# Query and row rings, transposed banks and the place of the normalisation in a three-round graph network

### What is the reference?

```python
h = relu(layernorm(x))
for i in range(3):                       # first layer
    m = h @ weight[i]
    agg = segment_sum(m[src], dst)       # 12,500 edges, zero elsewhere
    gi, gh = agg @ w_ih.T + b_ih, h @ w_hh.T + b_hh
    r, z = sigmoid(gi_r + gh_r), sigmoid(gi_z + gh_z)
    n = tanh(gi_n + r * gh_n)
    h = (1 - z) * n + z * h
x = x + h
h = relu(layernorm(x))                   # second layer
K, V, Q, E = h @ Wk + bk, h @ Wv + bv, h @ Wq + bq, edge_attr @ We + be
s = exp(clip(sum_over_head(K[src] * Q[dst] / sqrt(12) * E), -5, 5))
x = x + segment_sum(V[src] * s, dst) / (segment_sum(s, dst) + 1e-6)
```

### Which lines change?

In the first pass, x_rows has 16 slots instead of 8, the query ring 8 instead of 2, the ring of edge attributes 4 instead of 3; a query slot is released by the comparison instead of the count; ScalarE takes the signs three blocks ahead; GpSimd gathers all 99 source tiles there, with one semaphore for each ring slot, and VectorE takes 72 of their 99 statistics there. In edge1, the lead of the normalisation is 4 units instead of 2, and the destinations' half of it moves to VectorE. In all dense stages, two transposed banks and four h_t buffers; transposes and copies run two units ahead. In all2, all3a and all3b (`deep`) rings have 12 units, and pre_n, n and h_new are one buffer.

```diff
+DEEP_RING = 12
...
         def pool_round1(pool):
-            yield from gather(src_h, x, src_idx, got_x_src)
+            for t, task in enumerate(gather(src_h, x, src_idx, None, [src_got[t // J % RING] for t in range(E_TILES)])):
+                u = t // J
+                if t % J == 0 and u >= RING:
+                    yield lambda u=u: pool.wait_ge(src_got[u % RING], 16 * J * (u // RING))
+                yield task
             yield from gather(dst_h, x, dst_safe, got_x_dst)
...
-        BESIDE_MOMENTS = 7 * E_TILES // 10
-        ASK_RING, E_RING = 2, 3
+        BESIDE_MOMENTS = E_TILES + EDGE_UNITS - RING
+        ASK_RING, E_RING, X_RING = 8, 4, 16
+        STATS_EVERY, STATS_LAG, STATS_BESIDE = 4, 20, 24
...
-            x_rows = sb("x_rows", [P, RING, U * C // P], stack=st)
+            x_rows = sb("x_rows", [P, X_RING, U * C // P], stack=st)
...
                     if u % ASK_EVERY == 2 and u >= 6:
                         v = u // ASK_EVERY - 1
-                        sp.wait_ge(counted, v + 1)
+                        sp.wait_ge(parted, v + 1)
                         load_query(v + ASK_RING)
...
+                    if u % STATS_EVERY == 0 and 0 <= u - STATS_LAG < STATS_EVERY * STATS_BESIDE:
+                        source_stats(dve, (u - STATS_LAG) // STATS_EVERY)
...
+                for v in range(3):
+                    take_sides(v)
                 for v in range(EDGE_UNITS):
-                    act.wait_ge(q_loaded[v % ASK_RING], 32 * (v // ASK_RING + 1))
-                    nc.scalar.activation(side[v % ASK_RING][0:RANK_TILES, :], query[v % ASK_RING][:], ACTF.Sign, bias=tile_bias[:]).then_inc(sided, 1)
-                    if v:
-                        edges_out(v - 1)
-                edges_out(EDGE_UNITS - 1)
+                    edges_out(v)
+                    take_sides(v + 3)
...
+            deep = not edge and not norm
+            R = DEEP_RING if deep else RING
...
-                rz, pre_n, n, diff, h_new = ring("rz", 2 * C), ring("pre_n"), ring("n"), ring("diff"), ring("h_new")
-                h_t = [sb(f"{name}_h_t{k}", [C + 1, U], stack=st) for k in range(2)]
+                rz, n, diff = ring("rz", 2 * C), ring("n"), ring("diff")
+                pre_n, h_new = (n, n) if deep else (ring("pre_n"), ring("h_new"))
+                turns = 1 if edge else 2
+                h_ts = 2 * turns
+                h_t = [sb(f"{name}_h_t{k}", [C + 1, U], stack=st) for k in range(h_ts)]
...
-                NORM_AHEAD = 2 if edge else 4
+                NORM_AHEAD = 4
...
                         elif edge_norm:
-                            pe.wait_ge(normed_act, u + 1)
+                            pe.wait_ge(normed_dve, u + 1)
...
                         if edge:
+                            if edge_norm:
+                                pe.wait_ge(normed_act, u + 1)
...
-                        nxt = ahead(i, k, 1)
-                        if exists(*nxt, units):
+                        nxt = ahead(i, k, turns, R)
+                        if exists(*nxt, units, R):
                             turn_unit(*nxt)
...
+                    def norm_dve_edges(i, k):
+
+                        u = R * i + k
+                        dve.wait_ge(in_loaded[k // 2], IN * (i + 1))
+                        wait(dve, diff_done, u - R + 1)
+                        shift, rstd = (unit_of(edge_moment[:, m, E_TILES:2 * E_TILES], u) for m in (SHIFT, RSTD))
+                        for j in range(J):
+                            last = nc.vector.tensor_scalar(h[:, k, j:j + 1, :], h_in[:, k, j:j + 1, :], rstd[:, j:j + 1], shift[:, j:j + 1],
+                                                           ALU.mult, ALU.add)
+                        last.then_inc(normed_dve, 1)
...
                     def multiply(i, k):
 
-                        u = RING * i + k
+                        u = R * i + k
                         dve.wait_ge(rz_ready, u + 1)
-                        wait(dve, n_ready, u - RING + 1)
+                        if not deep:
+                            wait(dve, n_ready, u - R + 1)
+                        elif k % 2 == 0:
+                            dve.wait_ge(stored[k // 2], OUT * i + 1)
...
-                for n, (rows, got) in enumerate(((src_h, got_x_src), (dst_h, got_x_dst))):
-                    dve.wait_ge(got, ALL_TILES)
-                    for t in range(E_TILES):
-                        last = nc.vector.bn_stats(edge_stats[:, n * E_TILES + t:n * E_TILES + t + 1], rows[:, t:t + 1])
-                    last.then_inc(e_seen, 1)
+                for u in range(STATS_BESIDE, EDGE_UNITS):
+                    source_stats(dve, u)
+                dve.wait_ge(got_x_dst, ALL_TILES)
+                for t in range(E_TILES):
+                    last = nc.vector.bn_stats(edge_stats[:, E_TILES + t:E_TILES + t + 1], dst_h[:, t:t + 1])
+                last.then_inc(e_seen, 1)
```

More of the change, by code:

```diff
@@ L61, in wait, with each_unit @@
     eng.wait_ge(sem, value)
-def each_unit(eng, units, body):
-    whole = units // RING
-    for k in range(min(RING, units)):
+def each_unit(eng, units, body, ring=RING):
+    whole = units // ring
+    for k in range(min(ring, units)):
         body(0, k)
@@ L70, in each_unit, with ahead, width, exists @@
         with eng.Fori(1, whole - 1) as i:
-            for k in range(RING):
+            for k in range(ring):
                 body(i, k)
[L73 to L89, removed]
+    for u in range(max(ring, ring * (whole - 1)), units):
+        body(u // ring, u % ring)
+def ahead(i, k, d, ring=RING):
+    return i + (k + d) // ring, (k + d) % ring
+def width(i, k, units, ring=RING):
+    return 1 if isinstance(i, int) and ring * i + k == units - 1 else 2
+def exists(i, k, units, ring=RING):
+    return not isinstance(i, int) or 0 <= ring * i + k < units
 def build(nc, x, src_col, dst_col, dst_next_col, dst_tile, dst_tile_before, dst_back, dst_back_after, src_tab, rank_tab,
@@ L101, in dense_rows, with rows @@
     def dense_rows(table, first=0):
-        def rows(i, k, w):
-            u = RING * i + k
+        def rows(u, w):
             start = LAST_DENSE_ROW if isinstance(u, int) and first + u == DENSE_UNITS - 1 else (first + u) * U
@@ L163, in build @@
         dst_h = sb("dst_h", [P, E_TILES, C])
-        got_x_src, got_x_dst = sem("got_x_src"), sem("got_x_dst")
+        src_got = [sem(f"src_got{k}") for k in range(RING)]
+        got_x_dst = sem("got_x_dst")
         got_h = [sem(f"got_h{i}") for i in range(ROUNDS - 1)]
@@ L302, in build, with source_stats @@
         MOMENT_STEPS = 6
+        edge_stats = sb("edge_stats", [P, 2 * E_TILES, 6])
+        e_seen = sem("e_seen")
+        def source_stats(dve, u):
+            dve.wait_ge(src_got[u % RING], 16 * J * (u // RING + 1))
+            for t in range(u * J, u * J + J):
+                last = nc.vector.bn_stats(edge_stats[:, t:t + 1], src_h[:, t:t + 1])
+            last.then_inc(e_seen, 1)
         early = ExitStack()
@@ L319, in build @@
         with phase() as st:
-            x_rows = sb("x_rows", [P, RING, U * C // P], stack=st)
+            x_rows = sb("x_rows", [P, X_RING, U * C // P], stack=st)
             x_stats = sb("x_stats", [P, DENSE_UNITS * J, 6], stack=st)
-            x_loaded = [sem(f"x_loaded{k}", st) for k in range(0, RING, 2)]
+            x_loaded = [sem(f"x_loaded{k}", st) for k in range(0, X_RING, 2)]
             x_seen, x_step, x_rooted, x_scaled = (sem(n, st) for n in ("x_seen", "x_step", "x_rooted", "x_scaled"))
@@ L365, in _ @@
                     load_query(v)
+                for u in range(RING, X_RING, 2):
+                    load(u)
                 for u in range(0, DENSE_UNITS, 2):
                     sp.wait_ge(x_seen, min(u + 2, DENSE_UNITS))
-                    load(u + RING)
+                    load(u + X_RING)
                     if u % ASK_EVERY == 2 and u >= 6:
                         v = u // ASK_EVERY - 1
-                        sp.wait_ge(counted, v + 1)
+                        sp.wait_ge(parted, v + 1)
                         load_query(v + ASK_RING)
@@ L387, in project @@
                     pe.wait_ge(e_loaded[v % E_RING], 16 * (v // E_RING + 1))
-                    wait(pe, e_copied, v - 1)
+                    wait(pe, e_copied, v)
                     for j in range(J):
@@ L631, in store @@
                         for dest in h_dests:
-                            sp.dma_start(dest(i, k, w), flat_all(h_new, k, w)).then_inc(stored[k // 2], 16)
-                    for k in range(0, RING, 2):
+                            sp.dma_start(dest(u, w), flat_all(h_new, k, w)).then_inc(stored[k // 2], 16)
+                    for k in range(0, R, 2):
                         load(0, k)
-                    for k in range(0, RING, 2):
+                    for k in range(0, R, 2):
                         load_x(0, k)
@@ L661, in body @@
                             load(i + 1, k)
-                    each_unit(sp, units, body)
```

(37 more changed lines are left out.)

155 lines of the change are left out of this document (74 added, 81 removed).

### What does the profiler show before the change?

The page is one execution under the profiler, slowest core; times in us unless marked ns, Lnnn a source line. Parts: engine busy times, 40 slices in busy tenths (PEclk is TensorE's granted clock), DMA queues, the critical chain, the costliest instruction groups (busy, mean ns, idle before and its releaser), DMA issues. The chain is left out here.

```text
span 2136.7 us, 28079 instructions
## 1 busy us (share of the span) xinstructions
PE 1530.4 (72%) x6458; PEld 1113.8 (52%) x6458; DVE 1404.0 (66%) x3211; ACT 979.6 (46%) x2047; POOL 774.5 (36%) x704
## 2 busy tenths in 40 slices
PE   2454448999933666659899969788399788358885
PEld 1222225666622444436666658666278566247774
DVE  3222247999994333337889957699668699856664
ACT  0111117888833333435666623266333356245552
POOL 4700007773000000007750000188500388577775
PEclk9855558999967777779999989899789899655565
DMA  4644425665412111115654445478546488523220
GB/s 123 156 127 122 122 81 150 176 173 157 142 47 83 67 63 60 59 43 150 176 167 148 147 132 170 135 209 235 141 159 213 153 230 235 159 56 83 64 72 24
DMA packets 218956, 278.20 MB, mean 130 GB/s; under 512 B 27687, under 2 KB 183049, under 8 KB 218879
## 3 DMA queue, kind: packets, MB, share of 16 engines
q1 hardware_dynamic: 188255, 234.49, 35.5%
q0 software_dynamic: 22176, 33.12, 7.1%
q10 hardware_dynamic: 8448, 9.74, 1.5%
HBM read 171.52 MB, written 87.25 MB: 121 GB/s over the span
## 5 line engine op out<-in xcount | busy, mean ns | idle before, releaser
L179 POOL DMA_INDIRECT src_h<-h_table,src_row x198 | 237.5, 1199 | 791.3 <-POOLq L141 731.6
L708 PE MATMUL all_gates<-w_h,all_h_t 97*128 97x288 f32 x1572 | 427.3, 408 | 0.0
L708 PEld LDWEIGHTS all_gates<-w_h,all_h_t 97*128 97x128 f32 x1572 | 279.3, 191 | 56.6
L708 PE MATMUL edge_gates<-w_h,edge_h_t 97*128 97x288 f32 x594 | 225.0, 465 | 0.0
L712 PE MATMUL edge_gates<-w_f,edge_agg_t 97*128 97x288 f32 x594 | 220.3, 457 | 0.0
L768 ACT ACTIVATE all_rz<-all_gates 128x576 f32<-128x576 f32 x262 | 170.4, 650 | 104.1 <-PE all_gates L708 99.3
L768 ACT ACTIVATE edge_rz<-edge_gates 128x576 f32<-128x576 f32 x99 | 64.4, 650 | 301.6 <-PE edge_gates L712 299.0
L179 POOL DMA_INDIRECT src_h<-in_x,src_idx x99 | 98.2, 992 | 263.5 <-POOLq L141 209.3
L179 POOL DMA_INDIRECT dst_h<-x_edge,dst_row_idx x99 | 122.6, 1238 | 183.6 <-POOLq L141 153.7
L812 DVE TENSOR_TENSOR_SCAN edge_agg_t<-edge_goes_on,edge_agg_t,edge_agg_ps 96x384 f32<-96x384 f32 x99 | 99.4, 1004 | 111.7 <-PE edge_agg_ps L692 111.1
L379 PE MATMUL apart<-side,tile_step 102*126 102x384 f32 x66 | 54.1, 924 | 145.8 <-ACT side L535 145.8
(11 more groups left out here) (212 smaller groups left out, 3409.9 us busy)
## 6 DMA issues: line engine op xcount, KB each, us to landing
h_table<-all_h_new SPq DMA_DIRECT2D x130, 288.0 KB, 2.3
x_rows<-in_x SPq DMA_DIRECT2D x65, 288.0 KB
all_h_in<-in_x SPq DMA_DIRECT2D x65, 288.0 KB
all_h_in<-h_table SPq DMA_DIRECT2D x65, 288.0 KB
edge_v_in<-src_h SPq DMA_DIRECT2D x48, 288.0 KB
edge_goes_on<-goes_on SPq DMA_DIRECT2D x48, 288.0 KB
all3b_h_in<-h_table SPq DMA_DIRECT2D x33, 288.0 KB
all3b_x_in<-in_x SPq DMA_DIRECT2D x33, 288.0 KB
```

The lines of the kernel that those rows point to most:

```text
L179: yield lambda t=t: nc.gpsimd.indirect_dma_start(dest[:, t] if len(dest.shape) == 3 else dest[:, t:t + 1], None, table, bass.IndirectOffse ...
L708: last = nc.tensor.matmul(gates[par][:, j, 0:G3], h_t[par][:, P * j:P * (j + 1)], w_h[:], start=True, stop=True)
```

### How long did it take before?

| what | value |
|---|---|
| time, median of 3 runs | 2144.82 us (2140.8 to 2147.19) |
| time of the profiled execution | 2138.47 us |
| its span | 2136.7 us |
| PE busy | 1530.4 us (72%) |
| VectorE (DVE) busy | 1404.0 us (66%) |
| ScalarE (ACT) busy | 979.6 us (46%) |
| GpSimd (POOL) busy | 774.5 us (36%) |
| between the first dense and edge stage, 612 to 655 us | VectorE busy 37.25 us, 212 instructions |
| one statistic of a tile of sources (L950) | 243 ns, 99 for sources and 99 for destinations |
| one normalisation of a tile on VectorE (L801) | 323 ns |
| third round, second dense part, 1680 to 1840 us | VectorE busy 135.36 us, PE 129.02 us |
| store of a dense pair, issue to landing | 2.3 us |
| bytes moved by DMA | 278.20 MB, mean 130 GB/s |

### What did the forecast say?

The prediction took round trips and waits in the first pass and edge1 as the main limits, with PE and transfers next in the pass; savings 120 + 146 + 17 + 3 + 8 + 6 = 300 us gave 1845 us, range 1800 to 1895.

### Faster or slower?

New time over old: 0.8829, so faster.

The changed kernel takes 1890.6 us (median of 4 runs, 1888.4 to 1896.42) where the kernel before takes 2142.81 us on the same chips: a ratio of 0.8829, 95% interval 0.8798 to 0.8859. The profiled execution has a span of 1886.7 us, 250 us less than before.

| stage | before, us | after, us | difference |
|---|---|---|---|
| preparation and first pass | 321.7 | 174.2 | -147.5 |
| all1 | 294.1 | 353.9 | +59.8 |
| statistics between | 37.2 | 25.7 | -11.5 |
| edge1 | 305.8 | 150.6 | -155.2 |
| all2 | 280.5 | 251.1 | -29.4 |

What follows compares the result with a forecast made beforehand.

Steps and rivals of the forecast that it cites:

- The first pass: First pass: eight query slots, released by the comparison, remove ScalarE's wait for queries; 296 us becomes 175, 120 us less.
- The first edge stage: edge1: half the normalisations go to DVE and the lead doubles, so PE and DVE set about 155 us, 146 less.
- The statistics between: Stage between all1 and edge1: 72 statistics of 0.24 us leave it, 17 us less.
- The first dense stage: all1: DVE is busy 273 of 280 us, so the second bank brings at most a few us; 3 in the sum.
- The second dense stage: all2: PE at 248 and DVE at 236 of 280 us; deeper rings take perhaps 8 us.
- The two parts of the third dense stage: all3a and all3b: DVE at 134 of 152 us in the first part, worth 3 us, the second as much.
- The rival, that forming the candidate in place makes multiplications wait for stores: Dense stages: 131 pairs wait 2.3 us for old stores, about 300 us, leaving 2150 us; no chance of its own given.

### Why was the prediction right, in part by luck?

The forecast was 1845 us in a range of 1800 to 1895; 1890.6 us lies inside, near its upper end. The main cause of the measured gain is what was forecast: two loops lost a latency. With the way of the queries put back alone (a ring of 2 slots, released by the later of two steps, signs one block ahead), the kernel took 2036.14 us and the first pass 322.3 us instead of 174.2. With the normalisation of the first edge stage only two units of 384 rows ahead again, that stage took 278.9 us instead of 150.6. Together these two stages give 302.7 us, more than the 250 us by which the profiled execution got shorter; the other stages together gave 53 us back. The lead, below, is the number of units by which the normalisation runs ahead of the unit that VectorE multiplies.

- **The first pass, forecast -120 us, measured -147.5.** The forecast was that the wait for a query paces the pass and that without it transfers and PE do, both near their limits. The mechanism is shown by the run with the query's way put back. The size was off because the forecast put 175 us, 33 us above the 142 us that it had worked out for the transfers. The pass ran at a DMA share of 0.95 and 279 GB/s between 20 and 160 us, against 0.46 and 127 GB/s. PE's 146 us was no fixed floor either: the granted clock was 0.85 of full speed in place of 0.65 and PE needed 119 us; one comparison matmul took 796 ns (926 ns between 120 and 280 us before, at a granted clock of 0.52, near the lower of the two levels, 1.2 and 2.4 GHz). Before, PE had been busy half of the time there.
- **The first edge stage, forecast -146, measured -155.2 us.** The six normalisations stood in the loop of each unit. The forecast gave part of the cure to moving three of them to VectorE; that was wrong. With all six on ScalarE and the lead of 4, the stage took 151.5 us; with the move but the lead of 2, 278.9 us. The lead does it alone. With the wait gone the granted clock of the stage rose from 0.75 to 0.93, and PE's busy time fell from 189 to 125 us; the forecast had taken PE's time over from the second edge stage, where the clock was already 0.92, and so had this right without saying it.
- **The statistics between, forecast -17, measured -11.5 us.** 72 statistics of source tiles left the stretch between the first dense and the first edge stage for the first pass. 72 times 0.243 us counts each one's own length, but they overlap: 99 of them took 15.88 us, 0.16 us each, so 72 are 11.5 us. Mean lengths of short instructions in a row must not be added up.
- **The first dense stage, forecast a few us less, measured +59.8. This is the largest step that failed.** It was argued that VectorE is busy 273 of 280 us, so the second transposed bank brings a few us at most; that it could cost was not asked. With two units ahead, PE transposes unit u+2 before it multiplies unit u, while the normalisation still leads by 4, so PE takes up a unit's transposes two turns of the loop after its normalisation, where there had been three. The normalisation, the last piece of VectorE's body, thus joined the loop: the transposes waited 76 us for it in a window of 300 us, and a unit cost 2.7 us instead of 2.2. With one bank in this stage alone the kernel took 1833.72 us and the stage 294.2 us, as before. With two banks, rings of 12 and a lead of 4 it took 348.9 us, with the same rings and a lead of 5, 290.1 us: the distance is the cause. A lead of 5 in the ring of 8 made it 406.4 us, since the slot to be written was not free.
- **The second dense stage, forecast -8, measured -29.4 us.** The deeper rings and the two banks end PE's waits for loads: 16.5 us between 980 and 1200 us before, none between 720 and 930 after. The banks alone do not give it: with them and rings of 8 (and separate buffers for candidate and result, as before) the stage took 384.5 us. Rings of 12 beside one bank were not run, so how much of the 29 us is due to the rings alone stays open.
- **The two parts of the third dense stage, forecast -3 each, measured +18.4 and +21.0 us.** VectorE did finish earlier, about 143 us into the first part instead of 153, but the forecast never asked when GpSimd's 99 gathers end. They took 125 us of busy time before and 143 us after, and went on for 30 us (first part) and 25 us (second part) after VectorE's last instruction. Before, they had ended within 3 us of it in the first part, so the trace of the kernel before already showed a second limit close by. With the gather left out of the first part, that part took 146.9 us instead of 185.4.
- **The rival, that forming the candidate in place makes multiplications wait for stores, did not come true:** with 12 slots VectorE was busy 110 of 110 us in the first part of the third dense stage, from 1115 to 1225 us.

Sum of the misses: the two large stages were 37 us better than forecast and the second dense stage 21 us, the first dense stage 63 us, the parts of the third 45 us and the statistics 5 us worse; the stages that the forecast left out came out 6 us shorter, the attention stage above all, and why was not looked into. So the two large gains were understood, but that the total lies in the range is in part luck: without the 58 us by which three stages beat their forecasts it would have been about 1949 us, outside.

### What carries over to other kernels?

When a consumer is moved further ahead, the producer's lead has to grow by as much, and the ring has to have room for it: in the first dense stage two banks with a lead of 4 cost 60 us, with a lead of 5 in 8 slots 112 us, with 5 in 12 slots nothing. A stage in which neither an engine nor the transfers are near their limit, as the first pass was (PE at 146 of 296 us, a DMA share of 0.46), points to a round trip; look for the semaphore that releases the slot. Ask for each stage which engine ends last once the one at its limit gets faster, GpSimd's gathers included. Moving work to another engine is no substitute for taking it out of the loop: in the first edge stage it gave 27 of 155 us.

### What did the runs show of the hardware?

In the third dense stage, gathers issued by GpSimd slowed down beside a VectorE without pauses. Timeline of its first part (all3a) after, VectorE and GpSimd lines:

```profile
1139.70 2.07 POOL L180 DMA_INDIRECT src_h<-h_table,src_row  x1 [0.30 <-issue]
...
1140.18 0.77 DVE L910 TENSOR_TENSOR all3a_n<-all3a_x_in,all3a_n 128x576 f32<-128x576 f32 x1
...
1140.85 0.47 DVE L869 TENSOR_TENSOR all3a_n<-all3a_gates,all3a_rz 128x288 f32<-128x288 f32 x1
...
1141.22 0.76 DVE L920 TENSOR_TENSOR all3a_n<-all3a_n,all3a_diff 128x576 f32<-128x576 f32 x1
...
1142.07 1.39 POOL L180 DMA_INDIRECT src_h<-h_table,src_row  x1 [0.30 <-issue]
...
1142.55 0.47 DVE L869 TENSOR_TENSOR all3a_n<-all3a_gates,all3a_rz 128x288 f32<-128x288 f32 x1
...
1143.77 2.07 POOL L180 DMA_INDIRECT src_h<-h_table,src_row  x1 [0.30 <-issue]
```

A gather took 0.94 us where VectorE was idle, behind its last instruction in the same stage; here it takes 2.07 and 1.39 us in turn, two gathers in 4.07 us, and each ends (1141.77, 1143.46) 0.4 us after VectorE's multiplication L869, which reads one operand from PSUM. VectorE's instructions between those multiplications have both operands in SBUF. Windows and line groups of that stretch, 1115:1225, are:

```profile
1115.00:1225.00 110.00, 103.66 (x485) 76.17 (x484) 110.00 (x191) 72.54 (x136) 93.52 (x54) 1.00 0.80 233
...
L180 POOL DMA_INDIRECT src_h<-h_table,src_row x54 | 93.5, 1732 | 16.5 <-issue 16.5
```

1.73 us is the mean there, against 1.33 us (75 gathers, between 1400 and 1520 us) before the change at nearly the same DMA share (0.79) with VectorE busy 115 of 120 us. The transfers are not the reason: in the first pass, at a DMA share of 0.95, a gather took 0.94 us beside VectorE's statistics, which have one operand in SBUF. The Trainium skill, SBUF — State Buffer, section "Who interferes with whom", says that a VectorE instruction with two SBUF inputs contends with a GpSimd instruction that reads SBUF; the lengths here agree. The same section infers that such an instruction leaves descriptor generation alone; a gather here took up to 2.07 us beside it, and the measurement decides for this kind of gather. Yet a busy VectorE is not all of it: in the first dense stage with one bank, VectorE busy 247 of 250 us, a gather took 1.13 us, and with the in-place form, rings of 12 and a lead of 5, VectorE busy 230 of 230 us, 1.75 us. The in-place form is not enough by itself: with it, rings of 12 and a lead of 4, VectorE busy 83 of 100 us (200 to 300 us), a gather took 1.32 us, against 1.22 us in the changed kernel with separate buffers and VectorE busy 81 of 100 us.

```profile
L180 POOL DMA_INDIRECT dst_h<-in_x,dst_safe x63 | 83.1, 1320 | 19.2 <-issue 19.2
...
L180 POOL DMA_INDIRECT dst_h<-in_x,dst_safe x67 | 81.7, 1220 | 20.4 <-issue 20.4
```

So the length goes up most where the in-place form and the missing pauses come together; how they act on each other stays open, for no run has separate buffers and no pause at all.
